# Last operation of a layer-norm ending moved from VectorE to ScalarE, with two more small GpSimd operations per ending

**Profile.** The page is one execution under the profiler, slowest core; times in us unless marked ns, Lnnn a source line. Parts: engine busy times, 40 slices in busy tenths (PEclk is TensorE's granted clock), DMA queues, the critical chain, the costliest instruction groups (busy, mean ns, idle before and its releaser), DMA issues.

```text
span 2319.2 us, 40792 instructions
## 1 busy us (share of the span) xinstructions
PE 2234.2 (96%) x13218; PEld 1941.6 (84%) x13218; DVE 1521.8 (66%) x3602; ACT 905.9 (39%) x1943; POOL 1222.0 (53%) x1168
## 2 busy tenths in 40 slices
PE   8999999999999999999999999999989999999895
PEld 6888888888888888888888888888779998998774
DVE  5566666555566767666666667775546545988798
ACT  4333333333333433333333334232245555555444
POOL 1334444433444343655544554346457777787777
PEclk9999999999999999999999999999989999999998
DMA  5211212122111111112211111110464435997996
GB/s 170 73 64 64 73 64 82 64 87 77 65 64 64 47 37 46 46 64 87 71 44 37 37 40 44 39 36 19 192 249 147 141 111 185 305 303 247 317 319 213
DMA packets 112203, 257.22 MB, mean 111 GB/s; under 512 B 21618, under 2 KB 23282, under 8 KB 109056
## 3 DMA queue, kind: packets, MB, share of 16 engines
q1 hardware_dynamic: 83776, 187.35, 23.6%
q0 software_dynamic: 27936, 67.22, 8.7%
q10 hardware_dynamic: 288, 0.04, 0.0%
HBM read 160.36 MB, written 105.26 MB: 115 GB/s over the span
## 4 chain that ended last, share of the span: by engine, by line
PE 81%; DVE 9%; issue 3%; POOL 2%; DMA 2%; ACT 1%; DVEq 0%; SPq 0%; POOLq 0%; ACTq 0%
PE banks L115 23%; PE banks L117 23%; PE banks L116 23%; PE banks L121 6%; PE banks L755 2%; DVE xc L1111 2%; PE banks L492 1%; DVE b_Y L1111 1%; PE banks L782 1%; PE banks L530 1%; PE banks L588 1%; DVE b_small L1646 1%; DVE b_XL L1108 1%; DMA RG<-ys 1%; DVE W L1108 1%
## 5 line engine op out<-in xcount | busy, mean ns | idle before, releaser
L115 PE MATMUL banks<-W 128*128 128x512 f32 (+1 forms) x2040 | 752.0, 369 | 11.1 <-DVE W L1108 8.2
L117 PE MATMUL banks<-W 128*128 128x512 f32 (+1 forms) x2040 | 718.0, 352 | 0.0
L116 PE MATMUL banks<-W 128*128 128x512 f32 (+1 forms) x2040 | 715.8, 351 | 0.0
L115 PEld LDWEIGHTS banks<-W 128*128 128x128 f32 x2040 | 387.7, 190 | 59.1 <-DVE W L1108 8.2
L117 PEld LDWEIGHTS banks<-W 128*128 128x128 f32 x2040 | 386.7, 190 | 54.9
L116 PEld LDWEIGHTS banks<-W 128*128 128x128 f32 x2040 | 388.1, 190 | 46.6
L826 ACT ACTIVATE W<-banks 128x512 fp32r<-128x512 f32 x320 | 191.3, 599 | 521.2 <-DVE banks L1108 228.8
L1703 POOL TENSOR_TENSOR W<-S,W 128x512 fp32r<-128x512 f32 (+1 forms) x249 | 322.8, 1323 | 107.1 <-ACT W L826 106.4
L1703 POOL TENSOR_TENSOR X<-X,B 128x1024 f32<-128x1024 f32 x32 | 76.7, 2397 | 492.3 <-DMA X<-in_x 492.2
L826 ACT ACTIVATE W<-S 128x512 fp32r<-128x512 f32 (+1 forms) x256 | 161.9, 655 | 219.6 <-DVE S L1108 213.3
L1108 DVE TENSOR_TENSOR W<-banks,W 128x512 fp32r<-128x512 f32 x192 | 132.3, 689 | 119.7 <-ACT W L826 119.7
(11 more groups left out here) (164 smaller groups left out, 4531.6 us busy)
## 6 DMA issues: line engine op xcount, KB each, us to landing
RG<-ys SPq DMA_DIRECT2D x128, 256.0 KB, 4.3
XT<-in_xT SPq DMA_DIRECT2D x32, 512.0 KB, 3.6
X<-in_x SPq DMA_DIRECT2D x32, 512.0 KB, 3.6
x1d<-X SPq DMA_DIRECT2D x64, 256.0 KB, 2.2
wd<-RG SPq DMA_DIRECT2D x32, 512.0 KB, 3.9
W<-wd SPq DMA_DIRECT2D x16, 1024.0 KB, 15.6
out<-b_Y SPq DMA_DIRECT2D x64, 256.0 KB, 4.5
zd<-X SPq DMA_DIRECT2D x52, 256.0 KB, 2.0
```

Source lines behind the costliest of these rows:

```text
L115: e.matmul(o, ll, rh, start=start, stop=False, skip_group_check=True)
L116: e.matmul(o, lh, rl, start=False, stop=False, skip_group_check=True)
L117: return e.matmul(o, lh, rh, start=False, stop=stop, skip_group_check=True)
```

**Timings so far.**

- median of 3 runs: 2319.7 us (2319.36 to 2320.05)
- profiled execution: 2320.96 us, its span 2319.2 us
- TensorE (PE) busy: 2234.2 us, 96% of the span
- VectorE (DVE) busy: 1521.8 us, 66%
- GpSimd (POOL) busy: 1222.0 us, 53%
- ScalarE (ACT) busy: 905.9 us, 39%

**Computes.**

```python
def _layernorm(x, axis=-1, eps=1e-05):
    m = jnp.mean(x, axis=axis, keepdims=True)
    v = jnp.var(x, axis=axis, keepdims=True)
    return (x - m) / jnp.sqrt(v + eps)
...
x = L0_attn_in_seq                                  # (2, 4096, 512) float32
x = _layernorm(x + _L0_attn_ref(x, ...), axis=-1)
x = _layernorm(x + _L0_ffn_ref(x, ...), axis=-1)    # the endings
```

**Patch.**

`scale` leaves VectorE's program; ScalarE does it for all 64 tiles, as an activation with a scale and a bias per row, at the end of its part of iteration i. The bias, minus mean times reciprocal, takes two further small operations in GpSimd's `root`, which before were made for the last 12 tiles only; each waits for the one before it.

```diff
@@ scalar_program
     def scale(c):
         y, i = k.Y[k.plan.buffer["final", c]], c % 2
-        w.wait_ge(k.s_crs, 2 * c + 2 + 2 * (c - k.plan.late + 1))
+        w.wait_ge(k.s_crs, 4 * c + 4)
         w.wait_ge(k.s_o, c)
         e.activation(y[:], y[:], ACT.Identity, bias=k.sd2[:, i, 0:1], scale=k.sd2[:, i, 1:2]).then_inc(k.s_o, 1)
...
-        if k.plan.base.get(i - 4, 0) >= k.plan.late:
+        if i - 4 in k.plan.base:
             scale(k.plan.base[i - 4])
@@ vector_program
-    def scale(c):
-        y, i = k.Y[k.plan.buffer["final", c]], c % 2
-        w.wait_ge(k.s_crs, 2 * c + 2)
-        e.tensor_scalar(y[:], y[:], k.mv2[:, i, 0:1], k.sd2[:, i, 1:2], ALU.subtract, ALU.mult).then_inc(k.s_o, 1)
-
...
-        if k.plan.base.get(i - 4, k.plan.late) < k.plan.late:
-            scale(k.plan.base[i - 4])
@@ gpsimd_program
     def root(c):
-        i, n = c % 2, 2 * c + 2 * max(0, c - k.plan.late)
+        i, n = c % 2, 4 * c
         w.wait_ge(k.s_cm, 4 * c + 4)
         w.wait_ge(k.s_o, c - 1)
         e.tensor_scalar(k.sd2[:, i, 0:1], k.mv2[:, i, 1:2], EPS, None, ALU.add).then_inc(k.s_crs, 1)
         w.wait_ge(k.s_crs, n + 1)
         tt(k.sd2[:, i, 1:2], k.sd2[:, i, 0:1], k.mhalf[:, 0:1], ALU.pow).then_inc(k.s_crs, 1)
-        if c >= k.plan.late:
-            w.wait_ge(k.s_crs, n + 2)
-            e.tensor_scalar(k.sd2[:, i, 0:1], k.mv2[:, i, 0:1], -1.0, None, ALU.mult).then_inc(k.s_crs, 1)
-            w.wait_ge(k.s_crs, n + 3)
-            tt(k.sd2[:, i, 0:1], k.sd2[:, i, 0:1], k.sd2[:, i, 1:2], ALU.mult).then_inc(k.s_crs, 1)
+        w.wait_ge(k.s_crs, n + 2)
+        e.tensor_scalar(k.sd2[:, i, 0:1], k.mv2[:, i, 0:1], -1.0, None, ALU.mult).then_inc(k.s_crs, 1)
+        w.wait_ge(k.s_crs, n + 3)
+        tt(k.sd2[:, i, 0:1], k.sd2[:, i, 0:1], k.sd2[:, i, 1:2], ALU.mult).then_inc(k.s_crs, 1)
```

**Estimate beforehand.** TensorE was taken to bound the first stretch, and GpSimd's loop, in place of VectorE's, the second. Terms: +11 us there, +2 us for GpSimd's lag earlier, -4 us at the end, about +9 us: 2329 us, range 2311 to 2345.

**Effect.** Run time went up by 1.0%.

The kernel became slower: 2342.72 us (2339.51 to 2346.57, six runs) against 2319.53 us (2317.09 to 2321.04, six runs), a ratio of 1.0101, 95% interval 1.0088 to 1.0114. That is +23.2 us: inside the predicted range, which reached 2345 us, but two and a half times the forecast of +9 us. The profiled execution has a span of 2344.7 us, 25.5 us more than the profiled one of before, since it is one of the longer ones of its kernel.

A forecast was written before the change was run, and what follows sets the result against it.

The forecast's parts named there:

- VectorE's freed 0.6 us buys nothing in the first stretch: First 28 endings, to about 2150 us: TensorE is busy 99.47 of 100 us, so VectorE's saved 598 ns an ending gains nothing.
- GpSimd would lose only 2 us there: First stretch, one ending per two slots: GpSimd has little room, so 2 us were added for its lag.
- the two operations cost 0.6 us per ending: GpSimd's loop: added operations of 0.24 and 0.19 us, about 0.09 us idle ahead of each, 0.6 us together.
- in the second stretch GpSimd would become the bound: From about 2160 us: VectorE's loop falls to about 3.7 us, GpSimd's rises to about 4.85 us; some 18 endings, +11 us.
- That gain, forecast at 4 us: At the end, about six endings without GpSimd sends and loads, VectorE setting the pace: 0.6 us each, -4 us.
- ScalarE would wait for the bias ahead of its next slot's copy: First stretch: GpSimd's lag, put at 2 us, makes ScalarE wait for the bias before its next slot's copy.
- The other side: GpSimd's add and power shrink to about 0.25 and 0.57 us, its loop stays 4.2 us: 2313 us; faster by over 0.2%: 0.24.

**Why the prediction was wrong.**

The forecast was +9 us, 2329 us, with a range from 2311 to 2345 us. Measured were +23.2 us, 2342.72 us: the direction held and the time lies in the range, but the change is two and a half times the forecast, and it arises in another place. The main cause is GpSimd's loop in the first stretch, 1966 to 2160 us, where one ending falls on two slots. For each slot GpSimd issues a load and a send (the indirect DMAs that gather and scatter the slot's 128 rows), for each ending an add and a power, and now two operations more. These lengthen its part by 0.99 us per ending, the 27 intervals between its 28 endings make 26.7 us, and the stretch grew by 23.7 us, from 171.0 to 194.7 us. The operations alone suffice: with all four small operations, but the last step of the ending (the scale) left on VectorE, the kernel took 2353.98 us (there the two added operations were also longer, 0.48 and 0.46 us, beside VectorE's work). The scale alone does no harm: on ScalarE, with the two old operations (the subtraction of the mean left out), it took 2315.11 us.

- **That VectorE's freed 0.6 us buys nothing in the first stretch, since TensorE sets the pace.** Right: with the scale on ScalarE and no operation added, the stretch, from its first add to its 28th, took 171.8 us against 171.0. (In this stretch the scale took VectorE 0.55 us; 0.6 us is the average over all 52.)
- **That GpSimd would lose only 2 us there.** This is the step that failed: 23.7 us were lost there. No sum stood behind the 2 us. The groups by line of GpSimd in the kernel before, 1960 to 2140 us, would have given its room (busy us, mean ns, then idle us ahead and what ended it):

```profile
L1861 POOL DMA_INDIRECT ys<-b_Y,IDX x51 | 58.2, 1141 | 16.1 <-issue 11.4 <-PE banks L755 3.6 <-DVE b_Y L1108 1.0
L1851 POOL DMA_INDIRECT b_XN<-x1d,TOK x50 | 54.5, 1089 | 16.0 <-issue 14.7 <-POOL TOK L1703 1.0 <-PE banks L755 0.3
L1703 POOL TENSOR_TENSOR b_small<-b_small,mhalf 128x1 f32<-128x1 f32 x28 | 17.9, 638 | 2.3
L1867 POOL TENSOR_SCALAR b_small<-b_small 128x1 f32<-128x1 f32 x28 | 8.4, 300 | 7.3 <-DVE b_small L1648 6.9
```

  Of 41.7 us idle only 11.8 us are waits for another engine (3.6, 1.0, 0.3 and 6.9); the rest is gaps that wait for nothing else. GpSimd was 93% full (1 less 11.8/180) beside a TensorE busy 179.47 of 180 us. The room is 11.8 us at the most: of the 3.6 us ahead of the sends, 2.76 us are one wait, and the rest are gaps of 0.20 to 0.23 us, as long as those with no engine named. Work of 27.7 us, 0.99 us for each of the 28 endings in the window, does not go into that, and only some 3 to 5 us of it were taken up.
- **That the two operations cost 0.6 us per ending (0.24 and 0.19 us and two gaps).** Mis-sized: 0.99 us. The two operations and their own gaps are the 0.6 us, but the next send does not start right behind a short operation. Behind the power of 0.57 us the gap was 0.2 us, behind the product of 0.19 us it is 0.58 us; in both cases the send starts 0.77 us after the start of the operation ahead of it. So the 0.38 us that the gap grew come on top. Counted from start to start, the power is now 0.66 us ahead of the next operation, that one 0.33 us ahead of the product, and the product 0.77 us ahead of the send, where the power alone was 0.77 us ahead of it. With the product left out the stretch took 183.8 us, 10.9 us less, about 0.40 us per ending for an operation of 0.19 us.
- **That in the second stretch GpSimd would become the bound, at +0.6 us for some 18 endings.** The mechanism was right and the net was not. With the change in this stretch alone (its 24 endings come one per slot) the first eight intervals between endings grew from 34.1 to 41.3 us, 0.9 us each. But the kernel before then waits 6.2 us for gathered rows, where the slower one waits 2.2 us, and behind that, where GpSimd has no loads left, the new form needs 3.2 to 3.8 us per ending instead of 4.25. That gain, forecast at 4 us, is 6.0 us from the 15th to the 24th ending of the stretch (35.4 us instead of 41.3), of which 2.8 us are lost again behind it. In all, that kernel took 2319.74 us, ratio 0.9999. The forecast of +11 us less 4 us should have been zero.
- **That ScalarE would wait for the bias ahead of its next slot's copy.** Right: its wait for the bias, the last of GpSimd's four operations, is 41.2 us from 1966 to 2160 us, and VectorE's wait for ScalarE's copy went from 3.8 to 42.0 us. It is a link, not the cause.
- **The other side, that GpSimd's add and power would shrink without VectorE's scale and the kernel end at 2313 us.** They did in part (the power 734 ns on average against 847 ns, 1750 us to the end), but the added steps outweigh it. With no step added the kernel came to 2315.11 us.

**What to carry to other kernels.**

An engine's busy share is not its room: GpSimd was 77% busy (138.42 of 180 us) and 93% full, since each DMA that it issues has a gap of mostly 0.2 to 0.3 us ahead of it that no other engine ends. Before work is given to an engine, add up in the stretch itself what it really waits for, and count small operations from start to start, through to the instruction behind the last of them: here the gap ahead of the send grew when a shorter operation stood before it. And when a wait on a third engine grows by 40 us, put the work back alone on each side before calling it the cause: here it only passed on that GpSimd was late.

**What the runs showed of the hardware.**

VectorE's operations and GpSimd's hold each other up. With all four operations on GpSimd and the scale on VectorE beside them, the two added operations averaged 481 and 460 ns in the window from 1960 to 2140 us, and the send 1248 ns; with the scale on ScalarE they were 237, 193 and 1095 ns. In one ending of that kernel the first added operation lies beside the scale, takes 0.53 us instead of 0.24, and ends at 2048.43 us, 0.04 us behind it. The page "SBUF — State Buffer" of the Trainium skill, section "SBUF: two separate sides", says that the two engines share one port pair as an exclusive lock, where VectorE's operation is in a 2-port mode or has two inputs from SBUF: whichever starts first has it for the whole instruction, and the other fully blocks. The end of that first operation is in line with it, though no run here shows in which mode the scale ran; the send of that ending, which takes 1.53 us beside VectorE's two sums of gathered rows, ends 0.98 us behind them. The other way round, in the kernel before, VectorE's scale took 0.54 to 0.55 us nearly everywhere, and 1.90 us at 2257.36 us, where a GpSimd sum of two 128x512 tensors (1.30 us) lay beside it. ScalarE was not held up by this: its scale took 806 ns with two operations of GpSimd per ending and 814 ns with four, in the same window.

The second surprise is the 0.77 us from the start of a small GpSimd operation to the start of the send behind it, whether the operation takes 0.57 or 0.19 us. From 1960 to 2140 us it was 0.77 to 0.79 us in 22 of 28 endings before the change and in 22 of 24 after it. Behind a power of 1.05 us, four times before the change, it was 1.25 us, again a gap of 0.2 us. The profile calls the gap "issue", and no run here shows what fills it.
